# The attention heads of a four-layer graph network: staged inputs, output layout and the engine that turns one tile in eight

**Profile.** One profiled execution on the slowest core, in us unless ns is written; L12 is line 12 of the kernel. 1 busy time (PEld: TensorE's weight loads), 2 busy tenths in 40 slices (PEclk: granted clock), 3 DMA queues, 4 the chain that ended last, 5 costly groups with the idle time before them and its releaser, 6 DMA issues. The chain is left out here.

```text
span 3138.6 us, 55707 instructions
## 1 busy us (share of the span) xinstructions
PE 2562.4 (82%) x14130; PEld 1266.1 (40%) x14130; DVE 2494.1 (79%) x4175; ACT 2306.8 (73%) x3003; POOL 2029.7 (65%) x1120
## 2 busy tenths in 40 slices
PE   6856666666848999999999999999996887695785
PEld 4411111111434555555555555555553554353231
DVE  5689999999677888888888888888885898434895
ACT  1578888888548888888888888888885776221664
POOL 2379999999637777777777777777774001101786
PEclk9989999999959999999999999999998999796898
DMA  6187787878329999999999999999996000001000
GB/s 197 43 197 210 210 209 207 209 207 211 91 37 181 182 183 184 183 183 183 184 183 183 184 183 182 182 184 183 183 184 113 1 0 1 29 1 45 7 4 27
DMA packets 1147508, 435.36 MB, mean 139 GB/s; under 512 B 1106608, under 2 KB 1109808, under 8 KB 1146288
## 3 DMA queue, kind: packets, MB, share of 16 engines
q1 hardware_dynamic: 1147440, 434.52, 65.4%
HBM read 155.43 MB, written 6.29 MB: 52 GB/s over the span
## 5 line engine op out<-in xcount | busy, mean ns | idle before, releaser
L1364 POOL TENSOR_TENSOR Ln<-Z,Hn 128x1024 f16<-128x1024 f32 x512 | 1093.3, 2135 | 352.9 <-ACT Hn L1524 351.4
L1573 DVE CUSTOM_DVE_ANT_0 Z<-psS,neg 128x1024 f32<-128x1024 f32 x512 | 625.3, 1221 | 179.8 <-PE psS L1409 153.9
L1514 ACT ACTIVATE Z<-Z,nb,TS 128x1024 f32<-128x1024 f32 x512 | 630.5, 1232 | 129.6 <-DVE nb L1583 128.2
L845 POOL TENSOR_TENSOR X<-elu,cc 128x1024 f32<-128x1024 f32 x256 | 601.8, 2373 | 50.0 <-DVE elu L905 25.7
L1524 ACT ACTIVATE Hn<-Z 128x1024 f16<-128x1024 f32 x512 | 541.2, 1057 | 55.9 <-ACT Z L1514 42.3
L1409 PE MATMUL psS<-XT,GT 128*128 (+1 forms) x2048 | 530.5, 382 | 3.8 <-DVE mx L1573 1.6
L1425 PE MATMUL psAtt<-EH,XP 128*128 128x512 f16 x1024 | 391.6, 382 | 62.1 <-DMA EL<-Ln 60.7
L1426 PE MATMUL psAtt<-EL,XP 128*128 128x512 f16 x1024 | 391.0, 382 | 0.0
L926 ACT ACTIVATE elu<-v,aggP 128x1024 f32<-128x1024 f32 x256 | 294.0, 1149 | 77.6 <-DVE v L897 73.1
L860 PE MATMUL psB<-BS,SEL 128*128 (+1 forms) x512 | 162.4, 400 | 219.0 <-DVE v L897 212.2
L897 DVE SCALAR_TENSOR_TENSOR v<-hT,aggP,psB 128x1024 f32<-128x1024 f32 x256 | 325.5, 1271 | 12.5 <-PE psB L860 11.9
(11 more groups left out here) (341 smaller groups left out, 4444.9 us busy)
## 6 DMA issues: line engine op xcount, KB each, us to landing
cc<-coef_rows SPq DMA_DIRECT2D x512, 256.0 KB, 4.1
EH<-Hn SPq DMA_TRANSPOSE x512, 3.3
EL<-Ln SPq DMA_TRANSPOSE x512, 3.3
adjT<-in_adjT SPq DMA_DIRECT2D x4, 1024.0 KB, 12.1
adjn<-in_adj SPq DMA_DIRECT2D x8, 512.0 KB, 5.9
X<-in_x SPq DMA_DIRECT2D x2, 2048.0 KB, 9.8
gP<-in_xT SPq DMA_DIRECT2D x8, 256.0 KB, 5.3
adjT<-adjH SPq DMA_DIRECT2D x1, 2048.0 KB
```

The costliest lines, as they stand in the source:

```text
L845: pool.tensor_tensor(out=y[:, k, :], in0=el[:, k, :], in1=cc[:, k, :], op=ALU.mult)\
L1364: pool.tensor_tensor(out=Ln[:, r, :], in0=Z[:, r, :], in1=Hn[:, r, :], op=ALU.subtract)\
L1514: act.activation(Z[:, r, :], Z[:, r, :], ACT.Exp, bias=nb[:, r:r + 1], scale=TS[q][:, 0:1], accum_out=rs[q][:, t:t + 1]).then_inc(S["exps" ...
L1573: dve.tensor_tensor_reduce(out=Z[:, r, :], in0=psS[t % 2][:, :], in1=neg[:, t, :], scale=1.0, scalar=LOWEST, op0=ALU.add, op1=ALU.max, acc ...
```

**Timings so far.**

| What | Value |
|---|---|
| time, median of three runs | 3142.12 us |
| the profiled execution's own time | 3140.36 us |
| its span | 3138.6 us |
| busy over the span: TensorE, VectorE, ScalarE, GpSimd | 82%, 79%, 73%, 65% |
| SP DMA queue, share of the 16 DMA engines over the span | 65.4% |
| heads stage, roughly | from about 950 to 2400 us of the span |
| issues of `EH<-Hn` and of `EL<-Ln` (DMA transposes) | 512 each, 3.3 us to landing each |
| load of x (2048 KB) at the start | 9.8 us to landing |

**Task.**

```python
def gat_layer(x, graph, W, b):
    h = x @ W                                             # (8,1024,64) @ (64,128)
    s = jnp.einsum('bnd,bmd->bnm', h, h) * graph
    s = jnp.where(s == 0.0, NEG_INF, s)
    a = jax.nn.softmax(s, axis=2)
    return jnp.einsum('bnm,bmd->bnd', a, h) + b
heads = jax.vmap(lambda W, b: gat_layer(flow_x, graph, W, b))(Wh, bh)   # 8 heads
cat = jnp.moveaxis(heads, 0, 2).reshape(B, N, H * D)
x = jax.nn.leaky_relu(cat, negative_slope=0.01)
out = gat_layer(x, graph, W_out, b_out)                   # W_out (1024,64)
...
x = _layernorm(x + _L1_gnn_ref(x, adj, ...), axis=-1)
```

**Patch.** One tile in eight (tile 7 of each unit) has its high part turned by TensorE (8 transposes into PSUM, one VectorE copy into `EH`) in place of a DMA transpose. The high part of tiles 0 and 4 is taken by GpSimd in place of ScalarE. The weights are read from the table directly, so that the staging copies go and the loop body holds eight units (a batch) instead of two; the first and the last batch stand outside of the loop. The output features are kept transposed (`H2T`): per half unit two matmuls with 64 columns of weights and 512 of data write the two halves of PSUM's partitions, in place of eight matmuls with 64 columns of data. A new stage `l1_rows` folds and turns `H2T` back with 64 float32 matmuls. The high and low parts of the inverse sums move from VectorE to ScalarE and GpSimd. To make room, x is stored to DRAM in `l1_prepare` and loaded again in `l1_rows`, `Z` lies in x's place and `H2` in that of `XP`. The filling of `H2` with the constant term (GpSimd) goes. The diff, cut:

```diff
...
+                sp.dma_start(st["x_parked"].rearrange("p (t b f) -> p t b f", b=B, f=D), X[:, :, :, :]).then_inc(parked, 16)
+                sp.wait_ge(parked, 16)
...
-                pool.wait_ge(S["lin"], 1)
-                pool.tensor_copy(st["H2"][:, :, :, :].rearrange("p t b f -> p (t b) f"),
-                                 lin[:, :].unsqueeze(1).broadcast_to([P, NT * B, D])).then_inc(S["mask"], 1)
...
+    BY_PE = (7,)
+    BY_POOL = (0, 4)
+    BY_ACT = (1, 2, 3, 5, 6, 7)
...
         def phases(eng, unit):
...
+            for k in range(HEADS):
+                unit(0, k)
+            with eng.Fori(1, B - 1) as b:
+                for k in range(HEADS):
+                    unit(b, k)
+            for k in range(HEADS):
+                unit(B - 1, k)
...
+                    if t not in BY_PE:
+                        wait_high(sp, u, t)
+                        apart(sp, c)
+                        sp.dma_start_transpose(EH[half][:, :, cols(r)], Hn[:, r, :]).then_inc(hi_turned[r], 16)
...
+                def high(u, t):
+                    pool.wait_ge(S["exps"], NT * u + t + 1)
+                    wait_high_free(pool, u, t)
+                    apart(pool, c)
+                    pool.tensor_copy(Hn[:, t % 4, :], Z[:, t % 4, :]).then_inc(S["hi_pool"], 1)
...
+                def sums_low(i):
...
+                    pool.tensor_tensor(out=r16[:, 1, :], in0=rinv32[:, :], in1=r16[:, 0, :], op=ALU.subtract)\
+                        .then_inc(S["rinv"], 1)
...
-                def stage_scales(u, q, early=False):
...
-                    pool.tensor_copy(TS[q][:, :], tab[:, u % HEADS, SCALE_P:SCALE_N + 1]).then_inc(S["scales"], 1)
-
-                def stage_weights(u, q, early=False):
...
-                    pool.tensor_copy(TW[q][:, :], tab[:, u % HEADS, :]).then_inc(S["weights"], 1)
...
+                def turn_high(u, t):
...
+                    for j in range(NT):
+                        last = pe.transpose(psG16[:, cols(j)], Hn[:, t % 4, cols(j)], c["ident16"][:, :])
+                    last.then_inc(S["e_ps"], 1)
...
+                def times_wout(i, k):
                     pe.wait_ge(S["y"], i + 1)
-                    for t in range(4):
-                        pe.matmul(psY[:, cols(t, D)], OT[:, cols(t)], TW[q][:, WLIN:WLIN + D], start=True, stop=False)
-                        last = pe.matmul(psY[:, cols(t, D)], yr[:, cols(t)], TW[q][:, WOUT:WOUT + D],
-                                         start=False, stop=True)
-                    last.then_inc(S["h2_ps"], 1)
...
+                    pe.matmul(psY[0:D, :], tab[:, k, WLIN:WLIN + D], OT[:, :], start=True, stop=True)
+                    pe.matmul(psY[D:P, :], tab[:, k, WOUT:WOUT + D], yr[:, :], start=True, stop=True)\
+                        .then_inc(S["h2_ps"], 1)
...
+                def sums_high(i):
...
+                    act.activation(rinv32[:, :], rinv[:, :], ACT.Copy, scale=SUM_SCALE).then_inc(S["rinv_sc"], 1)
+                    act.activation(r16[:, 0, :], rinv[:, :], ACT.Copy, scale=SUM_SCALE).then_inc(S["rinv_hi"], 1)
...
+                def evict_high(u, t):
...
+                    dve.tensor_copy(EH[1][:, :, cols(t % 4)], psG16.rearrange("p (j n) -> p j n", n=P))\
+                        .then_inc(S["e_hi"], 1)
...
-                    dve.scalar_tensor_tensor(out=r16[:, 0, :], in0=rinv[:, :], scalar=SUM_SCALE, in1=rinv[:, :],
-                                             op0=ALU.mult, op1=ALU.max).then_inc(S["rinv_hi"], 1)
-                    dve.wait_ge(S["rinv_hi"], i + 1)
-                    dve.scalar_tensor_tensor(out=r16[:, 1, :], in0=rinv[:, :], scalar=SUM_SCALE, in1=r16[:, 0, :],
-                                             op0=ALU.mult, op1=ALU.subtract).then_inc(S["rinv"], 1)
...
+                        dve.tensor_tensor(out=dst, in0=psY[:, :], in1=dst, op=ALU.add).then_inc(S["h2"], 1)
...
+def l1_rows(nc, c, H2T, H2, X, x_parked):
...
+                sp.dma_start(X[:, :, :, :], x_parked.rearrange("p (t b f) -> p t b f", b=B, f=D)).then_inc(x_back, 16)
...
+                    for t in range(NT):
+                        last = pe.matmul(ps[b % 4][:, t, :], H2T[:, b, cols(t)], FOLD[:, :], start=True, stop=True)
+                    last.then_inc(turned, 1)
...
+                    dve.tensor_copy(H2[:, :, b, :], ps[b % 4][:, :, :]).then_inc(by_dve, 1)
...
+                    act.activation(H2[:, :, b, :], ps[b % 4][:, :, :], ACT.Copy).then_inc(by_act, 1)
...
+                st = dict(c, H2T=H2T, XT1=md.sb("XT1", [P, B, N], F16), XT2=md.sb("XT2", [P, B, N], F16),
+                          XP=XPH[:, :].rearrange("p (t b f) -> p t b f", b=B, f=2 * D),
+                          M12=md.sb("M12", [P, HEADS, D], F16), lin=md.sb("lin", [P, 1]), tab=w["l1"]["tab"],
+                          x_parked=x_parked, Z=X[:, :, :, :].rearrange("p (k t) b f -> p k (t b f)", k=4))
...
```

More of the change, by code:

```diff
@@ L1164, with reach @@
 SLOPE = 0.01
+def reach(eng, sem, value):
+    if not isinstance(value, int) or value > 0:
+        eng.wait_ge(sem, value)
 def l1_prepare(nc, w, c, X, st):
@@ L1313, in l1_heads, with there @@
         hi_turned = [m.sem(f"l1_hi_turned{r}") for r in range(RING)]
         lo_turned = [m.sem(f"l1_lo_turned{r}") for r in range(RING)]
[L1316 to L1321, removed]
-        def phases(eng, unit):
[L1325 to L1331, removed]
+        def there(u):
+            return not isinstance(u, int) or 0 <= u < U
@@ new lines, in wait_high, with wait_high_turned @@
+        def wait_high(eng, u, t):
+            if t in BY_POOL:
+                eng.wait_ge(S["hi_pool"], len(BY_POOL) * u + BY_POOL.index(t) + 1)
+            else:
+                eng.wait_ge(S["hi"], len(BY_ACT) * u + BY_ACT.index(t) + 1)
+        def wait_high_turned(eng, u, t):
+            if t in BY_PE:
+                reach(eng, S["e_ps"], len(BY_PE) * u + BY_PE.index(t) + 1)
+            elif t % 4 + 4 in BY_PE:
+                reach(eng, hi_turned[t % 4], 16 * (u + 1))
+            else:
+                reach(eng, hi_turned[t % 4], 16 * (2 * u + t // 4 + 1))
@@ L1333, in l1_heads, with wait_high_free @@
+        def wait_high_free(eng, u, t):
+            wait_high_turned(eng, u if t >= 4 else u - 1, (t + 4) % NT)
         with nc.Block() as block:
@@ L1336, in _, with turn, unit @@
             def _(sp):
[L1337 to L1346, removed]
+                def turn(u, t):
+                    half, r = t // 4, t % 4
+                    if r == 0:
+                        reach(sp, S["o_ps"], 2 * u + half - 1)
+                        apart(sp, c)
+                    if t not in BY_PE:
+                        wait_high(sp, u, t)
+                        apart(sp, c)
+                        sp.dma_start_transpose(EH[half][:, :, cols(r)], Hn[:, r, :]).then_inc(hi_turned[r], 16)
+                    sp.wait_ge(S["lo"], NT * u + t + 1)
                     apart(sp, c)
                     sp.dma_start_transpose(EL[half][:, :, cols(r)], Ln[:, r, :]).then_inc(lo_turned[r], 16)
-                def unit(u, q, first=False, second=False, last=False):
+                def unit(b, k):
                     for t in range(NT):
-                        turn(u, t, first)
+                        turn(HEADS * b + k, t)
                 phases(sp, unit)
@@ L1364, in low @@
+                def low(u, t):
+                    half, r = t // 4, t % 4
+                    wait_high(pool, u, t)
+                    reach(pool, lo_turned[r], 16 * (2 * u + half))
+                    apart(pool, c)
                     pool.tensor_tensor(out=Ln[:, r, :], in0=Z[:, r, :], in1=Hn[:, r, :], op=ALU.subtract)\
                         .then_inc(S["lo"], 1)
-                def stage_scales(u, q, early=False):
-                    if not early:
-                        pool.wait_ge(S["exps"], NT * (u - 1))
-                    pool.tensor_copy(TS[q][:, :], tab[:, u % HEADS, SCALE_P:SCALE_N + 1]).then_inc(S["scales"], 1)
@@ L1387, in _, with unit @@
-                stage_scales(0, 0, True)
+                def sums_low(i):
+                    pool.wait_ge(S["rinv_sc"], i + 1)
+                    pool.wait_ge(S["rinv_hi"], i + 1)
+                    apart(pool, c)
+                    pool.tensor_tensor(out=r16[:, 1, :], in0=rinv32[:, :], in1=r16[:, 0, :], op=ALU.subtract)\
+                        .then_inc(S["rinv"], 1)
+                def unit(b, k):
+                    u = HEADS * b + k
+                    for t in range(NT):
+                        if t in BY_POOL and there(u):
+                            high(u, t)
+                        if t == 1 and there(u - 1):
+                            sums_low(2 * u - 1)
+                        if t == 5 and there(u):
+                            sums_low(2 * u)
+                        if there(u):
+                            low(u, t)
@@ L1388, in _, with g_product @@
                 phases(pool, unit)
+                unit(B, 0)
             @block.tensor
```

(233 more changed lines are left out.)

176 lines of the change are left out of this document (53 added, 123 removed).

**Predicted.** The prediction took the DMA engines to bound the heads stage: 90 us from fewer transposes, a third counted lost, left 60, less 18 for the new stage, taking 3142 to 3098 us, range 3060 to 3145.

**Effect.** Slower: a run takes 0.61% more time than it did.

The changed kernel takes 3161.77 us (median of 4 runs, 3160.04 to 3162.12) against 3142.68 us before: a ratio of 1.0061, with a 95% interval from 1.0043 to 1.0078. It is slower, by 0.6%. The profiled execution's span went from 3138.6 to 3159.9 us.

The account below looks back on a forecast made before the run.

Parts of the forecast that it names:

- The stage's pace: Heads stage: DMA engines, 0.96 busy, bound it; a transpose takes 1.41 us, a unit 22.6, 64 units 1449.
- one in 16 fewer: Heads stage: one of 16 DMA transposes per unit removed, a unit falling 1.41 us to 21.2, the stage 90 us.
- a third: Heads stage: share of the 90 us gain counted as lost to engines close to the new DMA pace, leaving 60 us.
- The step that two matmuls with 64 columns of weights into the two halves of the partitions overlap: Heads stage, output matmuls: pairs overlap, as in the edge stage, giving back about 1.2 us of TensorE time per unit.
- the 1.7 us that were counted: Heads stage: time taken for a half unit's eight output matmuls before the change, from the two groups' overlapping busy time.
- the rival in which they did not overlap: Heads stage: paired matmuls run one after the other, TensorE needs 22.9 us per unit, about 3180 us; slower had 0.12.
- what could stop the gain: Heads stage, per unit: TensorE ends near 20.9 us, GpSimd about 20 of 21.2, ScalarE loses two copies of 1.06 us.
- the added stage: Turning features back at the end: 64 matmuls at about 0.2 us, evictions and a barrier, some 18 us added.
- 60 less 18: Whole kernel: 60 us gained in the heads stage less 18 us for the new stage, from 3142 to 3098 us.

**Why the prediction was wrong.**

The prediction said 3098 us, within 3060 to 3145, and faster with 0.83. The kernel took 3161.8 us, outside of the range and on the other side.

**What was right.** The stage's pace was read as that of the DMA transposes, at 1.41 us each, so that one in 16 fewer would be worth 90 us. The runs confirm the price: with the loop rolled, giving the 64 tiles that TensorE turned back to the DMA took the kernel from 3114.4 to 3205.0 us, 90.6 us. So no part of this gain was lost to nearly full engines, for which the prediction had taken off a third. Only the name of the limit needs care: it is the SP queue, which issues one transpose after the other without a pause. Whether the 1.25 us of an issue are its own or follow the DMA engines, which were 0.95 busy with the loop rolled, was not taken apart. The step that two matmuls with 64 columns of weights into the two halves of the partitions overlap was right too: both groups show the same 28.4 us busy, and in the timeline each of the two starts at 2393.37 us and the pair takes 1.07 us, where the eight matmuls of before took 1.9 us from the first start to the last end, more than the 1.7 us that were counted. The Trainium skill (TensorEngine Tiling (Array Packing), Available Configurations) lists the configuration of 128 rows by 64 columns as two tiles; the trace agrees. So the rival in which they did not overlap, at 3180 us, is not the reason either, though its time came closer.

**The step that failed.** The prediction asked what could stop the gain, looked only at the engines' busy times, counted a third of the gain as lost to their being nearly full, and had no term for the widening of the loop body from two units to eight: it took it as free. That widening is the main cause of the outcome: with the loop rolled back to two units and the rest of the change kept, the kernel took 3114.4 us, 47 us less, and was 0.9% faster than before; within the heads stage the wide loop cost 58 us (1469.8 against 1411.8). The reverse agrees: the kernel before with only its loop widened took 3207.9 instead of 3143.0 us. It is mainly TensorE's loop that costs: with eight units for TensorE alone the time was 3163.4 us, and 47 of the stage's 58 us were still there. In the kernel before, with two units, no engine fetched instructions from 1050 to 2350 us; with eight, TensorE's arrive by DMA in packets of 16 KB, about one per unit, in the middle of a stage whose limit is the issuing of DMAs. With the wide loop of all engines the trace also shows five stops of about 5 us in the SP queue at the end of a pass. They are not the cause: with two units a pass ends four times as often, each time with a gap of 0.7 us, and all gaps of the stage together are 213.4 us with the wide loop and 211.0 rolled.

What gets longer are the issues themselves. With TensorE's loop alone wide, 51 issues took over 1.7 us between 1000 and 2340 us, each at the same time as a packet of 16 KB, and all issues of the stage together 45.8 us more than with the loop rolled; the gaps between them grew by 1.3 us only, and for other engines the queue waited 1.7 us in all. So it is not that TensorE comes late and with it what the transposes wait for. How a packet, which takes 0.9 to 2.0 us, lengthens an issue by about 0.7 us, for instance by holding up one DMA engine and through it the transposes, was not taken apart. The Trainium skill (Runtime: NRT & Kernel Launch, Instruction fetch mechanics) says that the sequencer refills its instruction memory in blocks of 16 KiB through a DMA queue of its own, and that the cost of crossing from one block to the next is mostly hidden. The trace agrees with the blocks (1.69 MB in 103 packets); it does not agree that they are hidden: here TensorE's cost 49 us (3163.4 less 3114.4). The same section calls full unrolling preferable where possible; in this kernel the more unrolled loop was slower both times.

**Two smaller terms.** The prediction had no term for the SP queue's own work between two issues. Since GpSimd makes the high parts of two tiles and ScalarE the rest, these are counted apart, the queue's two waits of a tile are for different values, and one gap per tile is 0.18 instead of 0.11 us; with the copies back on ScalarE and the same value for both waits, the rolled kernel went from 3114.4 to 3093.4 us. And the added stage was put at 18 us, with 0.2 us per matmul as in the heads stage. Its matmuls took 27.6 us, 0.43 us each, at a granted clock of 0.50 (1.2 GHz): the price was read where the clock was 1.00. (The prediction's own sum, 60 less 18, gives 3100 us and not 3098.)

**The sum**, from the spans of the profiled executions, with the heads stage from the first transpose's issue to the end of the last:

| Part | us |
|---|---|
| start of the stage, 931.4 to 927.1 | -4.3 |
| heads stage: all that the change does besides fewer transposes and the wide loop (loop of two units, weights copied again, no tile turned by TensorE, 1502.3, less before, 1469.7) | +32.6 |
| heads stage: 64 transposes fewer (1411.8 less 1502.3) | -90.5 |
| heads stage: loop of eight units (1469.8 less 1411.8) | +57.9 |
| from the end of the stage to the end, 737.5 to 763.1 | +25.6 |
| span, 3138.6 to 3159.9 | +21.3 |

Of the 32.6 us, 7 are the stop behind the first issue (8.0 against 0.8 us), which all kernels with the change have and whose cause is open; most of the rest fits the longer gap, 0.07 us for each of 512 tiles being 36 us at most and 21 as measured with one value for both waits.

**What to carry to other kernels.**

Before widening a loop body, look for instruction packets in the DMA queues during the stage: if the present body runs without any, nothing is fetched for it, and a wider one can put instruction traffic into the stage, at a price that counts in full where the issuing of DMAs is the limit. Where a queue issues back to back, its own work between two issues is on the path, so let neighbouring waits be for the same value. Take the price of a matmul from a row at the clock that the new stage will have, not from the busiest stage.

**What was not expected of the hardware.**

TensorE's instruction supply alone, 73 packets of 16 KB in 1300 us beside about 880,000 packets of 256 bytes, cost 49 us of 3163 us, nearly all of it in DMA issues that took longer. In the kernel before no instruction was fetched for 1300 us. A second value to wait for costs the SP queue 0.07 us per tile.
